# A mixture-of-experts dispatch: one batch's router chain moved to VectorE, and weight loads issued two pairs ahead of row loads

## The diff under test

Four things are changed. SP splits the load of a pair into its weights and its blocks (the two loads of rows); the weights are issued two pairs ahead, and the wait for the ring's buffer stays with the weights. Batch 2's ties and split of scores run on DVE instead of POOL, within steps 0 and 1 and ahead of batch 3's residual, and POOL sends the first tile of batch 2 ahead of batch 3's `rstd2`. Batch 3's own chain moves one to three steps later (its scores from step 4 to 5, its softmax from 4 to 6, its slots from 5 to 7, its block table from 6 and 7 to 8). The rows of `zs` are numbered by partition, so that a partition's results of a batch are one run of 4 KB instead of four of 1 KB.

```diff
+AHEAD = 2
-            def load_pair(s):
+            def load_weights(s):
                 k = s % RING
                 if s >= RING:
                     sp.wait_ge(z_done[k], 32 * (s // RING))
+                _, (second,) = nc.values_load_multi_w_load_instructions(
...
+                sp.dma_start(w2_up[k][HS:P, :], w2m[HS:P, bass.ds(second * D, D)]).then_inc(blk_in[k], 16)
+
+            def load_blocks(s):
+                k = s % RING
                 _, rows = nc.values_load_multi_w_load_instructions(
...
                 for i in range(2):
                     sp.dma_start(xblk[k][:, i * ROW:(i + 1) * ROW], xs[bass.ds(rows[i], P), :]).then_inc(blk_in[k], 16)
-                sp.dma_start(w2_up[k][HS:P, :], w2m[HS:P, bass.ds(second * D, D)]).then_inc(blk_in[k], 16)
             sp.wait_ge(tab_ready, 1)
+            for s in range(AHEAD):
+                load_weights(s)
             sp.wait_ge(sent, 16 * 2 * NT * (B - 1))
             for s in range(RING):
-                load_pair(s)
+                load_blocks(s)
+                if s + AHEAD < RING:
+                    load_weights(s + AHEAD)
...
             for s in range(RING, NES):
-                load_pair(s)
+                load_weights(s)
+                load_blocks(s)
             sp.wait_ge(tab_ready, 2)
             sp.wait_ge(dead_in, 16)
             sp.wait_ge(fill_in, 16 * E)
+            for s in range(NES, NES + AHEAD):
+                load_weights(s)
             sp.wait_ge(sent_last, 16 * 2 * NT)
             for s in range(NES, NSB):
-                load_pair(s)
+                load_blocks(s)
+                if s + AHEAD < NSB:
+                    load_weights(s + AHEAD)
...
+            results = zs[0:2 * B * S, :].rearrange("(p i s) d -> p i s d", p=P, s=2)
             for b in range(B):
-                sp.dma_start(zl[b], zs[2 * b * S:2 * (b + 1) * S, :].rearrange("(t p s) d -> p t s d", p=P, s=2)).then_inc(zl_in[b], 16)
+                sp.dma_start(zl[b], results[:, b * NT:(b + 1) * NT]).then_inc(zl_in[b], 16)
...
             send(1, range(NT))
-            break_ties(2)
-            chosen_scores(2)
+            send(2, range(1))
             rstd2_step(3)
-            split_scores(2)
-            send(2, range(NT))
+            send(2, range(1, NT))
             second_copy(3)
             send(3, range(NT))
...
                 if j == 0:
                     router_softmax(B - 2)
-                if j == 2:
+                    ties_here(B - 2)
+                if j == 1:
                     slots(B - 2)
                     places(B - 2)
...
-                if j == 4:
-                    router_scores(B - 1)
-                if j == 6:
+                if j == 8:
                     block_counts(1)
-                if j == 7:
-                    block_rows(1)
                 if j < NSTEP:
                     p_step(j)
-                if j == 2:
-                    shift2(B - 1)
+                if j == 0:
+                    choose(B - 2)
+                    carry_step(B - 2)
+                if j == 1:
+                    split_here(B - 2)
+                    weights(B - 2)
+                if j == 6:
+                    router_softmax(B - 1)
+                    ties_here(B - 1)
                 if j < NSTEP:
                     gate(j)
                 if j >= 2:
                     move_y(j - 2)
-                if j == 0:
-                    choose(B - 2)
-                    carry_step(B - 2)
                 if j == 1:
                     residual(B - 1)
                     ln2(B - 1)
                 if j == 2:
-                    weights(B - 2)
                     block_counts(0)
-                if j == 4:
-                    router_softmax(B - 1)
-                    last_ties()
+                if j == 3:
+                    shift2(B - 1)
+                if j == 5:
+                    router_scores(B - 1)
+                if j == 6:
                     choose(B - 1)
                     carry_step(B - 1)
-                if j == 5:
+                if j == 7:
                     slots(B - 1)
                     places(B - 1)
-                    last_split()
+                    split_here(B - 1)
                     weights(B - 1)
+                if j == 8:
+                    block_rows(1)
...
-    token = (np.arange(NI)[None, :] * P + np.arange(P)[:, None]).astype(np.int32)
+    place = (np.arange(P)[:, None] * NI + np.arange(NI)[None, :]).astype(np.int32)
...
-        (2 * token).view(f),
-        (2 * token + 1).view(f),
+        (2 * place).view(f),
+        (2 * place + 1).view(f),
```

More of the change, by code:

```diff
@@ L265, in load_pair @@
                     sp.wait_ge(z_done[k], 32 * (s // RING))
+                _, (second,) = nc.values_load_multi_w_load_instructions(
+                    tab[0:1, 2 * s + 1:2 * s + 2], [SP_ENGINE], min_val=0, max_val=E,
+                    skip_runtime_bounds_check_because="a count of at most 8 comparisons that hold")
+                sp.dma_start(w2_up[k][HS:P, :], w2m[HS:P, bass.ds(second * D, D)]).then_inc(blk_in[k], 16)
+            def load_blocks(s):
+                k = s % RING
                 _, rows = nc.values_load_multi_w_load_instructions(
@@ L268, in load_pair @@
                     skip_runtime_bounds_check_because="a block's row follows from counts that sum to 4096")
-                _, (second,) = nc.values_load_multi_w_load_instructions(
-                    tab[0:1, 2 * s + 1:2 * s + 2], [SP_ENGINE], min_val=0, max_val=E,
-                    skip_runtime_bounds_check_because="a count of at most 8 comparisons that hold")
                 for i in range(2):
                     sp.dma_start(xblk[k][:, i * ROW:(i + 1) * ROW], xs[bass.ds(rows[i], P), :]).then_inc(blk_in[k], 16)
-                sp.dma_start(w2_up[k][HS:P, :], w2m[HS:P, bass.ds(second * D, D)]).then_inc(blk_in[k], 16)
             sp.wait_ge(tab_ready, 1)
+            for s in range(AHEAD):
+                load_weights(s)
             sp.wait_ge(sent, 16 * 2 * NT * (B - 1))
             for s in range(RING):
-                load_pair(s)
+                load_blocks(s)
+                if s + AHEAD < RING:
+                    load_weights(s + AHEAD)
             sp.wait_ge(frow_ready, 1)
@@ L377, in send @@
             def send(b, tiles):
-                if tiles[0] == 0:
+                if 0 in tiles:
                     pool.wait_ge(pads, 11)
@@ L571, in _ @@
                     move_block(j + 1)
-                if j == 3:
-                    move_x2(B - 1)
-                if j == 4:
+                if j == 6:
                     router_exp(B - 1)
@@ L577, in _ @@
                     move_u(j)
+                if j == 4:
+                    move_x2(B - 1)
                 if j == 0:
@@ L727, in places, with ties_here, split_here @@
                 dve.tensor_tensor(tok(eqb[:, :]), tok(posm[:, :]), per_token(pos_b), ALU.is_equal).then_inc(eqb_ready, 1)
-            def last_ties():
+            def ties_here(b):
                 lower = cst[:, C_LT:C_LT + E * E].unsqueeze(1).broadcast_to([P, NT, E * E])
                 eq3 = ceq[:, :].rearrange("p (t n) -> p t n", t=NT)
-                dve.wait_ge(gcmp, 2 * B)
+                dve.wait_ge(gcmp, 2 * b + 2)
                 dve.tensor_tensor(eq3, eq3, lower, ALU.mult).then_inc(ties_ready, 1)
-                dve.wait_ge(ties_ready, B)
+                dve.wait_ge(ties_ready, b + 1)
                 dve.tensor_tensor(cgt[:, :], cgt[:, :], ceq[:, :], ALU.add).then_inc(gcmp_ready, 1)
[L737 to L741, removed]
+            def split_here(b):
+                dve.wait_ge(chosen_ready, b + 1)
+                dve.tensor_tensor(gm[:, :], gs[:, :], chosen[:, b * NT * E:(b + 1) * NT * E], ALU.mult).then_inc(gm_chain, 1)
+                dve.wait_ge(eqb_ready, b + 1)
+                dve.wait_ge(gm_chain, 2 * b + 1)
                 dve.tensor_tensor(gmb[:, :], gm[:, :], eqb[:, :], ALU.mult).then_inc(gm_chain, 1)
-                dve.wait_ge(gm_chain, 2 * B)
+                dve.wait_ge(gm_chain, 2 * b + 2)
                 dve.tensor_tensor(gm[:, :], gm[:, :], gmb[:, :], ALU.subtract).then_inc(split_ready, 1)
@@ L1182, in _ @@
             for j in range(NSTEP + 2):
+                if j == 1:
+                    rank_tokens(B - 2)
                 if j + 1 < NSTEP:
                     turn_block(j + 1)
-                if j == 3:
-                    turn_x2(B - 1)
                 if j < NSTEP:
@@ L1192, in _ @@
                     project(B - 1)
+                if j == 4:
+                    turn_x2(B - 1)
                 if j == 5:
+                    router(B - 1)
+                if j == 7:
                     rank_tokens(B - 1)
@@ L1196, in _ @@
                     turn_h(j - 1)
-                if j == 1:
-                    rank_tokens(B - 2)
                 if j >= 2:
                     down(j - 2)
-                if j == 3:
-                    router(B - 1)
```

## The computation

```python
x = x + xattn(layernorm(x), ctx)            # 16 heads, 77 context tokens
xf = layernorm(x).reshape(-1, 128)          # 2048 tokens
scores = softmax(xf @ gate_w.T, axis=-1)    # 8 experts
_, idx = lax.top_k(scores + gate_b, 2)
w = take_along_axis(scores, idx, axis=-1)
rw = zeros((T, E)).at[arange(T)[:, None], idx].add(w)
h = silu((xf @ w1 + b1) * (xf @ w3 + b3))   # each expert, 176 hidden
y = einsum('te,ted->td', rw, h @ w2 + b2)
z = expert(xf, sw1, sb1, sw3, sb3, sw2, sb2)
return x + y + z
```

## The kernel as it stood

| what | value |
|---|---|
| median of three runs | 239.53 us (238.85 to 239.78) |
| the profiled execution | 240.84 us, span 238.7 us |
| busy: PE, DVE, ACT, POOL | 178.0, 149.2, 108.3, 119.6 us |
| granted TensorE clock, mean | 0.934 of full speed |
| chain of waits, by engine | PE 25%, DVE 21%, DMA 14%, SP's queue 13%, issue 12%, POOL 9% |
| scatters to `zs` (x40) on POOL | 38.6 us busy, 964 ns each, 2.3 us to landing |
| row loads `x_all<-xs` (x40), weight loads `w_up<-w2m` (x20) | 1.9 us, 2.1 us to landing |
| results `vw<-zs` (x4, 512 KB each) | 5.9 us to landing |

### Profiler output for the unedited kernel

The page is one execution under the profiler, slowest core; times in us unless marked ns, Lnnn a source line. Parts: engine busy times, 40 slices in busy tenths (PEclk is TensorE's granted clock), DMA queues, the critical chain, the costliest instruction groups (busy, mean ns, idle before and its releaser), DMA issues.

```text
span 238.7 us, 4203 instructions
## 1 busy us (share of the span) xinstructions
PE 178.0 (75%) x1308; PEld 143.2 (60%) x1308; DVE 149.2 (62%) x372; ACT 108.3 (45%) x215; POOL 119.6 (50%) x143
## 2 busy tenths in 40 slices
PE   0744998996999699859866708789598969999400
PEld 0613887895998599859645506567475747666300
DVE  4469979879689978961588461865244443444244
ACT  0413864755674556462536302355364555655000
POOL 2299750401972277227825720377746554756400
PEclk9999999999999799979997965999999999999955
DMA  6300101189030011001100112245333332311195
GB/s 172 141 3 3 18 5 7 9 323 413 35 114 25 17 37 57 4 0 45 45 0 25 45 47 61 69 117 139 105 95 94 84 109 74 104 37 49 47 329 191
DMA packets 20392, 19.68 MB, mean 82 GB/s; under 512 B 8211, under 2 KB 17299, under 8 KB 20100
## 3 DMA queue, kind: packets, MB, share of 16 engines
q1 hardware_dynamic: 17681, 14.62, 20.5%
q0 software_dynamic: 2304, 4.79, 5.5%
q10 hardware_dynamic: 387, 0.01, 0.1%
HBM read 13.42 MB, written 6.91 MB: 85 GB/s over the span
## 4 chain that ended last, share of the span: by engine, by line
PE 25%; DVE 21%; DMA 14%; SPq 13%; issue 12%; POOL 9%; ACT 5%; POOLq 1%
PE ps_m L1016 7%; PE ps_t L997 5%; DVE lg L630 4%; DVE mx L626 4%; DMA zs<-vw,x_all 4%; DMA w_up<-w2m 4%; SPq L273 4%; POOL xs L386 3%; PE ps_lg L1117 3%; DMA vw<-zs 3%; POOL xs L388 3%; SPq L274 3%; SPq L266 2%; PE ps_lg L984 2%; SPq L286 2%
## 5 line engine op out<-in xcount | busy, mean ns | idle before, releaser
L395 POOL DMA_INDIRECT zs<-vw,x_all x40 | 38.6, 964 | 23.0 <-DVE vw L824 15.7
L1117 PE MATMUL ps_lg<-w_up_sb,xbt 128*128 (+1 forms) x112 | 40.4, 485 | 0.3 <-ACT xbt L520 0.3
L1016 PEld LDWEIGHTS ps_m<-vw,pt 128*128 128x128 f32 x320 | 38.2, 194 | 1.6 <-issue 1.0
L1016 PE MATMUL ps_m<-vw,pt 128*128 128x99 f32 (+1 forms) x320 | 38.9, 277 | 0.0
L802 DVE TENSOR_TENSOR lg<-ps_lg,lg 128x352 f32<-128x352 f32 x28 | 14.7, 524 | 31.8 <-ACT lg L526 30.1
L487 ACT ACTIVATE lg<-lg 128x1232 f32<-128x1232 f32 x16 | 19.7, 1231 | 30.1 <-DVE lg L630 30.1
L997 PE MATMUL ps_t<-cst,lg 128*128 128x128 f32 x160 | 26.3, 302 | 7.8 <-ACT lg L487 4.6
L495 ACT ACTIVATE pt<-ps_t 128x512 f32<-128x512 f32 (+1 forms) x48 | 23.3, 518 | 12.6 <-PE ps_t L997 12.2
L997 PEld LDWEIGHTS ps_t<-cst,lg 128*128 128x128 f32 x160 | 20.0, 157 | 11.7 <-ACT lg L487 6.5
L386 POOL DMA_INDIRECT xs<-xpa,idx_a x16 | 15.9, 996 | 20.3 <-DVE xpa L750 16.1
L810 DVE SCALAR_TENSOR_TENSOR h_sb<-lg 128x352 f32<-128x352 f32 x28 | 14.7, 525 | 16.0 <-ACT lg L538 15.4
(11 more groups left out here) (170 smaller groups left out, 354.9 us busy)
## 6 DMA issues: line engine op xcount, KB each, us to landing
x_all<-xs SPq DMA_DIRECT2D x40, 66.0 KB, 1.9
vw<-zs SPq DMA_DIRECT2D x4, 512.0 KB, 5.9
w_up_sb<-w_up SPq DMA_DIRECT2D x1, 1584.0 KB, 6.8
up_last_sb<-up_last SPq DMA_DIRECT2D x1, 1584.0 KB, 10.1
out<-acc SPq DMA_DIRECT2D x4, 256.0 KB, 2.7
x_all<-x SPq DMA_DIRECT2D x1, 768.0 KB, 6.5
w_up<-w2m SPq DMA_DIRECT2D x20, 32.0 KB, 2.1
zs<-vw,x_all POOLq DMA_INDIRECT x40, 2.3
```

What stands on the lines that cost most here:

```text
L395: pool.indirect_dma_start(zs, bass.IndirectOffsetOnAxis(ap=xblk[k][:, i * ROW + P:i * ROW + P + 1].bitcast(u32), axis=0), yo[k][:, i * D:( ...
L1016: last = pe.matmul(ps_m[:, o + w0:o + w1], tile_of(pt[i % 2], c), vw[:, v0 + w0:v0 + w1], start=(c == 0), stop=(c == NZC - 1))
L1117: last = pe.matmul(dst, tile_of(xbt[j % 2], i), w_up_sb[:, cols], start=True, stop=True)
```

## Forecast, written ahead of the run

The prediction took a ring of seven buffers, not an engine, to bound the kernel from pair 7 on. Sum: 239.5 + 10 (ring) - 1 (results) = 248.5, rounded down to 248 us; range 243 to 252 us.

## Timing with the edit

New time over old: 1.0614, so slower.

The kernel became slower: 254.35 us (median of four runs, 253.58 to 258.56) against 239.66 us for the kernel before (four runs), a ratio of 1.0614 with a 95% interval of 1.0565 to 1.0663. The profiled execution took 254.63 us, its span is 252.8 us, 14.1 us longer than the span before.

A forecast was written before the change was run, and what follows sets the result against it.

The forecast's parts named there:

- The ring as what bounds pairs 7 to 19: From pair 7 on, seven buffers bound the kernel, not an engine; acting as six, they add about 9 to 11 us.
- one turn for three pairs instead of four: Rows wait for a scatter one pair later, so a turn advances three pairs: 4.2 us a pair instead of 3.2.
- four operations: In the loop of waits before the change, four later operations were said to follow a pair's transposes, then a scatter.
- The length of a turn: Pairs 7 to 19: a turn, 12.3 us before, stays near 12.5 us because SP issues as much in it.
- a shorter turn with fewer pairs in flight: Allowance on the ring's turn at the end of the sum: 248.5 rounded down to 248 us.
- the front: Before pair 7: first rows about 3 us sooner, batch 3's sends 0 to 3 us later; nothing reaches the end.
- So the early gain dies there.: At pairs 7 and 8, waiting for first scatters queued behind batch 3's sends, the roughly 3 us gained is lost.
- Batch 2's earlier sends: Batch 2's router leaves GpSimd, where its sends began at 127.90; they were expected 3 to 4 us sooner.
- The first pair's rows: At the start of batch 2's pairs, rows expected about 3 us sooner, following the earlier sends.
- The results in longer runs: At the end of the kernel, results read in longer runs may cost 1 us less of the 7.06 us.

## Afterwards

### Why the direction was right and the size too small

The forecast was 248 us, in a range of 243 to 252; measured were 254.35 us. The main cause is that SP's order of waits shortens the ring of buffers from seven pairs to six. SP works its queue in order. The weights of pair s+2 wait for the scatter of pair s-5 and are issued ahead of the rows of pair s+1, which need only the scatter of s-6; so the rows wait for the younger one. With that look-ahead changed alone, from two pairs to one, the kernel took 243.58 us instead of 254.35; with three it took 279.89. A turn of the ring advanced four, three and two pairs with one, two and three pairs of look-ahead, and took 12.2 to 14.1 us each time. With the new loads alone in the kernel before, the time was 252.02 us, 4.7% above it. The second cause is the later place of batch 3's router chain: moved back, with the weights one pair ahead, it gave 237.71 us.

The Trainium skill, in "DMA: Bandwidth & Descriptors", section "Anatomy of one DMA — SWDGE (gpsimd) path", says that DMA engines do not wait on semaphores and that such a wait happens on the issuing sequencer before dispatch. That section is about GpSimd's transfers; the traces agree for SP's: SP's queue had 26.2 us of waiting for scatters in 11 waits after the change and 6.9 us in 7 before.

Point by point:

- The ring as what bounds pairs 7 to 19, and one turn for three pairs instead of four: right. The prediction had 38.1 us for these twelve pairs before and 9 to 11 us more after; measured were 49.5 us, 11.4 us more. The mechanism was right, and it measured 1.4 us more than the 10 that went into the sum. (Of the loop it says that four operations lie between a pair's transposes and the next scatter; the trace before has six in the first turn. Nothing in the sum rests on it.)
- The length of a turn, taken as 12.5 us, and the forecast rounded down by 0.5 us for a shorter turn with fewer pairs in flight: the turns from pair 7 to pairs 10, 13 and 16 took 13.7, 12.2 and 13.5 us, where those before took 12.3, 13.7 and 12.1. The turn got no shorter. The 12.2 us is a turn at the full clock. The other two hold a group of four up matmuls at the lower TensorE level, 1.2 GHz, that took 2.56 and 2.65 us where they take 1.43 us at 2.4 GHz, with PE waiting 7.62 us for rows before the first of them. From 171 to 183 us the granted clock was 1.00 before the change and 0.62 after. That the ring's longer waits also cost clock was not in the prediction. (The clock is not the only thing that lengthens a turn: the one of 13.7 us before the change ran at the full clock, with a weight load of 3.15 us on its chain instead of 2.0.) The Trainium skill, in "TensorE: Matmul & The Clock Gate", section "HAM oscillation — how this bites in real kernels", tells of work that is shorter than the wait for its next data and so starts cold each time; this trace agrees for some turns (2.56 us after a wait of 7.62 us, 2.65 after one of 2.64) and not for all (1.43 us after one of 2.77 us).
- The step that failed was the front: "So the early gain dies there." The prediction let batch 3's sends start 0 to 3 us later, and then put nothing for it into the sum, as if the delay could only eat the gain of the earlier rows. But pair 7 waits for the first scatter, and that scatter stands behind batch 3's sends in POOL's order, so pairs that come earlier cannot make up for it. The sends began 3.9 us later (156.51 against 152.62), the first scatter came 3.9 us later, pair 7 came 3.3 us later, and from there on nothing but 0.6 us at the tail was won back. With these 3.3 us the sum would have been 251.8 us instead of 248.5; the ring's 1.4 us and 0.4 us at the tail make up most of the rest. In the steps before, there was a gain: the last pair ahead of pair 7 was turned at 164.07 instead of 165.70. PE then waited for pair 7.
- The early gain did not have to die. With batch 3's chain back in its old steps and the weights one pair ahead, the kernel took 237.71 us, 5.9 us less than with the later chain (243.58); with SP's old loads the same step back gave 236.88 instead of 249.48 us. Those two kernels are 1.4% (0.3 to 2.5) and 1.2% (0.6 to 1.9) faster than the kernel before. So the later place of batch 3's chain lost the time, not batch 2's move.
- Batch 2's earlier sends: right, 3.5 us sooner (124.39 against 127.90), forecast 3 to 4. The first pair's rows were turned at 140.47 instead of 143.99, forecast about 3 us.
- The results in longer runs, forecast at 1 us less: right in kind, with 0.6 us in this trace. From pair 19 to the end 28.8 us against 29.4; from the first issue of the read-back to the end of the last addition 10.2 us against 10.9. Before, VectorE waited 1.35 us for the third batch, with two batches' additions still to do; after, each batch but the first had landed by the time its turn came, or within 0.16 us.

The sum with the measured terms is 239.5 + 3.3 + 11.4 - 0.6 = 253.6 us, against 254.35 measured.

What stays open is why the later chain costs more with the old loads (12.6 us by the medians, 10.4 us by the runs that the ratios use) than with the weights one pair ahead (5.9 us). In the one trace of the former batch 3's sends began at 161.88, 5 us later than in the latter. Its first pair was turned 1.5 us later (142.38 against 140.88), and from 140 to 150 us the granted clock was 0.67 instead of 1.00: the router's eight matmuls of batch 3, which stand there in PE's order, took 1.51 us of the chain instead of 0.79. One trace alone shows this, so it is a hint and the cause is not shown.

### What to carry to other kernels

When loads that share a ring are split and one part is issued ahead of the other from one queue, the part ahead must not carry a wait that is younger than that of the part behind it: a look-ahead of n pairs in one in-order queue takes n-1 buffers from the ring (seen here for one, two and three). Count how many steps a turn of the ring advances, before and after; here the first buffer lost cost 10.8 us and the second 25.5 us, while every engine was idle a quarter of the time or longer. And where a queue serves an early and a late piece of work in order, as POOL serves batch 3's sends and then the scatters, a piece moved later delays all that stands behind it, so put the delay into the sum in full and do not set it against a gain elsewhere.

### What the runs showed of the hardware that was not expected

A longer wait cost twice: once as idle time and once as matmuls at the lower level after it. With the weights three pairs ahead PE waited 5.35 us for the rows of pair 11, the four up matmuls after it took 2.35 us on the chain instead of the 1.2 to 1.3 of a step without a wait, and the mean granted clock of the execution was 0.846, against 0.934 before the change. And reading 512 KB as runs of 4 KB instead of 1 KB in device memory shortened the landing only a little: 5.5 to 5.8 us in the median of four in the six kernels with the longer runs, against 5.9 and 6.0 us in the two without, although the number of packets of an execution fell from 20392 to 18857. The tail gained all the same: from the first issue to the end of the last addition the six took 9.7 to 10.2 us and the two 10.9, and only the two have a wait of 1.35 or 1.50 us for the third batch. The six also have batch 2's router on VectorE; no run changes the length of the runs alone.
